# Slot attention with a mixture of experts: the first context load moves from SyncE's queue to GpSimd's

**Trace summary.** How to read it: one execution, slowest core, us unless ns; L and a number is a source line. 1 busy time by engine, 2 the same in 40 slices (tenths; PEclk the granted TensorE clock), 3 DMA queues, 4 the chain that set the end, 5 groups by cost and what they waited for, 6 DMA issues and landing times.

```text
span 121.1 us, 5554 instructions; the slowest of 8 cores (118.5 to 121.1 us)
## 1 busy us (share of the span) xinstructions
PE 98.7 (81%) x1884; PEld 90.3 (75%) x1884; DVE 98.1 (81%) x311; ACT 84.5 (70%) x221; POOL 69.6 (57%) x107
## 2 busy tenths in 40 slices
PE   0043280998799999999999999999897996999991
PEld 0023070787579999999999999998896986999991
DVE  1338889897998888788888999888987568999792
ACT  3025937979999897855869565798873688777930
POOL 5200209397995849897887978798894702005000
PEclk9999999999999999999999999999999589999999
DMA  2699999995000000000000000000000000000000
GB/s 48 133 305 327 307 231 337 417 330 235 0 5 0 5 5 5 0 8 5 0 8 0 5 0 5 8 3 5 3 5 0 5 3 0 8 0 5 19 0 19
DMA packets 2266, 8.50 MB, mean 70 GB/s; under 512 B 384, under 2 KB 960, under 8 KB 1728
## 3 DMA queue, kind: packets, MB, share of 16 engines
q1 hardware_dynamic: 1952, 7.96, 20.9%
q10 hardware_dynamic: 288, 0.20, 0.8%
HBM read 8.05 MB, written 0.11 MB: 67 GB/s over the span
## 4 chain that ended last, share of the span: by engine, by line
PE 58%; issue 12%; POOL 9%; DMA 8%; DVE 5%; ACT 5%; SPq 1%; DVEq 0%; POOLq 0%; ACTq 0%
PE unit_ps L454 9%; PE score_ps L349 8%; DMA ctx_raw<-ctx 8%; PE score_ps L439 7%; PE unit_ps L403 5%; PE unit_ps L368 5%; PE unit_ps L286 5%; PE unit_ps L380 5%; POOL attn L1030 3%; PE unit_ps L392 2%; PE score_ps L357 2%; PE unit_ps L329 2%; PE unit_ps L385 2%; PE unit_ps L395 2%; ACT ctx_cols L687 2%
## 5 line engine op out<-in xcount | busy, mean ns | idle before, releaser
L1030 POOL TENSOR_TENSOR attn<-soft,attn 125x336 f16<-125x336 f32 x24 | 20.4, 856 | 2.8 <-ACT attn L731 2.6
L349 PE MATMUL score_ps<-qk,ctx_cols 128*128 128x56 f16 x432 | 15.0, 189 | 0.9 <-ACT ctx_cols L687 0.7
L349 PEld LDWEIGHTS score_ps<-qk,ctx_cols 128*128 128x128 f16 x432 | 13.8, 98 | 2.3 <-issue 2.2
L994 POOL TENSOR_TENSOR ctx_raw<-ctx_raw,ctx_rstd 128x768 f32<-128x768 f32 x6 | 11.7, 1958 | 5.4 <-DVE ctx_rstd L1159 5.4
L454 PE MATMUL unit_ps<-w_t,hidden 128*128 128x128 f16 x192 | 12.3, 219 | 1.3 <-DVE hidden L1301 1.2
L1220 DVE SCALAR_TENSOR_TENSOR soft<-score_ps,rden 125x336 f32<-125x336 f32 x24 | 12.1, 502 | 0.8 <-DVE rden L1214 0.7
L1210 DVE TENSOR_REDUCE den<-score_ps 125x6 f32<-125x336 f32 x24 | 11.8, 497 | 0.9 <-ACT score_ps L726 0.7
L439 PE MATMUL score_ps<-ycols,w_t 128*128 128x112 f16 x192 | 12.4, 228 | 0.1
L1036 POOL TENSOR_TENSOR w_t<-w_raw,w_t 128x512 f16<-128x512 f32 x10 | 11.6, 1157 | 1.5
L454 PEld LDWEIGHTS unit_ps<-w_t,hidden 128*128 128x128 f16 x192 | 11.0, 98 | 1.8 <-issue 1.5
L286 PE MATMUL unit_ps<-ident,ctx_rows 128*128 128x128 f16 x96 | 9.2, 250 | 3.9 <-ACT ctx_cols L687 3.3
(11 more groups left out here) (136 smaller groups left out, 264.2 us busy)
## 6 DMA issues: line engine op xcount, KB each, us to landing
w_raw<-w1t SPq DMA_DIRECT2D x2, 1024.0 KB, 16.4
w_raw<-w2t SPq DMA_DIRECT2D x2, 1024.0 KB, 20.7
ctx_raw<-ctx SPq DMA_DIRECT2D x2, 768.0 KB, 11.2
ctx_raw<-ctx SPq DMA_DIRECT2D x2, 384.0 KB, 7.1
ctx_raw<-ctx SPq DMA_DIRECT2D x1, 672.0 KB
gru_sb<-gru_wt SPq DMA_DIRECT2D x1, 384.0 KB, 10.4
qkv_sb<-wqkv ACTq DMA_DIRECT2D x1, 192.0 KB, 6.8
x_in<-x SPq DMA_DIRECT2D x1, 112.0 KB, 2.7
```

The lines of the kernel that those rows point to most:

```text
L349: mm = pe.matmul(score_ps[:, 2 * (s % 2) + half, c * SLOTS:(c + 1) * SLOTS], ctx_cols[:, 2 * b + half, cp, c, :], qk[:, qp, b, :], start=( ...
L994: nc.gpsimd.tensor_tensor(rows, rows, ctx_rstd[:, j].unsqueeze(2).to_broadcast([128, HALF, D]), ALU.mult).then_inc(scaled_by_pool, 1)
L1030: nc.gpsimd.tensor_tensor(attn[0:TP, s % ARING, LO, chunks_of(half)], soft[0:TP, s % SRING, chunks_of(half)], attn[0:TP, s % ARING, HI, ch ...
```

**Starting point.**

| what | before |
|---|---|
| time, median of 3 runs (lowest to highest) | 123.35 us (123.02 to 123.56) |
| profiled execution: its own time | 122.77 us |
| profiled execution: span of the slowest core (3) | 121.1 us |
| spans of the 8 cores | 118.5 to 121.1 us |
| mean granted TensorE clock of a core | 0.986 to 1.000 |
| busy: TensorE, VectorE, ScalarE, GpSimd | 81%, 81%, 70%, 57% |
| DMA q1 (SyncE), share of 16 engines | 20.9%, 7.96 MB |
| DMA q10 (ScalarE), share of 16 engines | 0.8%, 0.20 MB |
| loads of 384 KB of the context, issue to landing, median | 7.1 us |

**Computes.**

```python
def xattn(slots, P, ...):
    Pn = P * rsqrt(mean(P * P, -1) + eps) * input_norm_w
    k_proj, v_proj = Pn @ Wk.T, Pn @ Wv.T
    for _ in range(3):
        sn = rmsnorm(slots, slot_norm_w)
        scores = einsum('bkd,bmd->bkm', sn @ Wq.T, k_proj) * SCALE
        attn = softmax(scores, axis=-2)
        attn = attn / (sum(attn, -1) + EPS)
        slots = gru_cell(einsum('bkm,bmd->bkd', attn, v_proj), slots, ...)
    return slots

x = x + xattn(layernorm(x), ctx_1024, ...)
x = x + ffn(layernorm(x), router_w, w1, w2)     # top 2 of 8 experts, gelu
```

**Patch.** SyncE no longer issues the load of the first half of batch 0. GpSimd issues the same load, of the same rows into the same place with the same semaphore, as the first instruction of its program, ahead of its constants.

```diff
+        def first_rows(chunks):
+
+            rows = ctx.rearrange("b t d -> (b t) d")[0:128 * CHUNKS]
+            return rows.rearrange("(p c) d -> p c d", c=CHUNKS)[:, chunks]
...
             sp.dma_start(x_in[:], rows_of(x)).then_inc(x_loaded, DMA)
-            load_ctx(0, slice(0, HALF), ctx_loaded[0])
             load_ctx(0, slice(HALF, CHUNKS), ctx_loaded[1])
             load_ctx(1, slice(0, CHUNKS), ctx_loaded[2])
...
         def _(pool):
             chain = Chain(pool, pool_order)
+            pool.dma_start(ctx_raw[:, 0, 0:HALF], first_rows(slice(0, HALF))).then_inc(ctx_loaded[0], DMA)
```

**Outcome.** Run time went up by 2.1%.

The changed kernel took 125.86 us (median of 4 runs, 125.43 to 126.74), the kernel before 123.20 us in the same rounds: 2.66 us more, a ratio of 1.021 with a 95% interval of 1.016 to 1.026. The profiled execution took 125.74 us; its cores' spans are 121.5 to 124.0 us, and core 1, not core 3, is the slowest. The granted clock is 0.986 to 1.000, as before.

The account below looks back on a forecast made before the run. It took the program's start as bound by the context's landing and ScalarE's and VectorE's order. 123.35 + 0.5 x (-0.9) + 0.5 x 0.8 = 123.3, rounded up to 123.4 us for GpSimd's unpriced issue; range 122.2 to 124.9.

Parts of the forecast that it names:

- The start is bound by the landing and by the fixed order: Program start: context landing and ScalarE's and VectorE's order bind it; most of a shift should reach the end.
- The issue on GpSimd costs nothing there up to 2 us: GpSimd's constants come one issue later, but it later idles 2.11 us, so up to 2 us is free.
- A second queue may fill the engines between 3 and 6 us: Transfer engines, 3 to 6 us: 6 tenths busy at 133 GB/s, room that a second queue may fill.
- the good case: Core 3's start: second half takes first one's place, lands near 8.2 us, gains about 0.9 us; weighted 0.5.
- If the two halves share the engines: Start: both land near 9.2 us, squares 0.4 us later on core 3, at most 0.8 on core 5; weighted 0.5.
- the sum: Whole kernel time: 123.35 + 0.5 x (-0.9) + 0.5 x 0.8 = 123.3 us, rounded up to 123.4.
- The two cases: Start: gain of 0.9 us or loss of at most 0.8 us, each weighted 0.5, claimed to about cancel.
- The strongest way to slower: GpSimd's descriptors start late, first half lands near 10 us, second square 1.2 us later, 124.6 us; no separate chance.
- Batch 1's landing hardly moves: From 6 us: same bytes, engines 9 tenths busy at 305 GB/s, so batch 1's landing should hardly move.

**Why the prediction was wrong.**

The main cause: in a queue of its own the first half of batch 0 no longer stood ahead of the loads behind it. GpSimd's queue moved its first packets at 4.7 to 6.1 us only, and SyncE's queue, where these loads followed the second half, took 48% to 66% of the engines' time from 7 to 9 us, GpSimd's 33% to 46%. The half landed 3.0 us later in the median of the cores (ScalarE's square of it, the first work on the context, started at 10.68 instead of 7.65 us), ScalarE's fixed order moved the squares of both halves and all that follows, and nothing later took it up: 125.86 us against 123.20.

- *The start is bound by the landing and by the fixed order, so a shift there reaches the end.* Right. On core 3 the second square moved by 2.6 us and the span by 2.3; on core 5 by 4.0 and 4.4.
- *The issue on GpSimd costs nothing there up to 2 us.* Right. It took 0.78 us and the constants came 1.3 us later, but on core 3 VectorE still idled 3.75 us for the first sum of squares.
- *A second queue may fill the engines between 3 and 6 us.* Wrong. On no core did GpSimd's queue move anything before 4.6 us, and up to 6 us it moved 0.09 of its 0.39 MB at most.
- *In the good case the second half takes the first one's place and lands near 8.2 us.* It came about so, at 8.6 us on core 3 (7.1 us after an issue at 1.49 us), but it bought nothing: ScalarE squares the first half first and waited 8.15 us for it.
- *If the two halves share the engines, both land near 9.2 us, 0.4 us later on core 3 and at most 0.8 on core 5.* This is the step that failed. It let the moved half share the engines with the second half only, but SyncE's queue does not stop there: the moved half landed 2.4 to 3.9 us after the second one, and the second square came 2.6 us later on core 3 and 4.0 on core 5. With SyncE's loads from batch 1 on held back until the half had landed, its square came at 8.56 us in the median, on core 3 at 8.90, near what the step says (on core 5 at 8.21, still 1.4 us later than before); with them in the queue, at 10.68. Those loads cost 2.1 us, a term that the sum left out. The Trainium skill, DMA: Bandwidth & Descriptors, "Queues, rings and completion order", states that each engine takes turns between the queues that have work; by that rule a load shares with whatever the other queues hold until it has landed, and the trace agrees: from 7 to 9 us on core 3, GpSimd's queue had 42.7% and SyncE's 49.8% of the engines.
- *The two cases cancel.* They did not: the loss was not bounded by the second half's landing, and the gain was closed off by ScalarE's order.
- *The strongest way to slower: GpSimd's descriptors start late, the first half lands near 10 us, the second square is 1.2 us later, 124.6 us.* The way was right in part and its size too small: the half landed at 11.3 us on core 3, and the second square came 2.6 us later. GpSimd's own start does not explain it: with all of SyncE's loads but x held back, the first packets came at 3.3 to 3.5 us and the first square at 7.22 us, no later than before the change.
- *Batch 1's landing hardly moves.* On core 3 it did not (12.1 us before, 12.3 after); on core 1 it went from about 10.3 to 13.8 us. It set nothing: its squares no longer waited.

Losing the first place in the order was not the main cause: with the two halves swapped within SyncE's queue the kernel took 123.83 us, a ratio of 1.003 (0.998 to 1.008). There the swapped half still stood ahead of batch 1.

What share of the loss is GpSimd's late entry and what its turns is settled only in part. The same load from ScalarE's queue, issued at the same time, entered on time and landed together with the second half, as the failed step has it, with its square at 8.64 us in the median: 2.0 us sooner than from GpSimd, but with the projections behind it instead of beside it. Entering on time, or holding the later loads, each took back about 2 of the 3.0 us, so the two costs go together and do not add up. Neither gave the kernel's time back (126.76 and 126.33 us, one run each), since each made another load late. That the landing sets the time is read from the cores: with the later loads held back, the four cores that got batch 1 in time had spans of 120.3 to 120.9 us, against 121.6 to 124.0 in the changed kernel.

**What to carry to other kernels.**

In these runs a place near the front of a queue was a priority over what was issued behind it: ScalarE's first square came at 7.65 us with its half first in SyncE's queue, at 9.01 with it second, and at 10.68 with it in a queue of its own, where it shared with everything that the other queues held and not only with its neighbour. When you price such a move, add the bytes that will be in flight beside it until it lands, and look at when the new queue's first packet can come, not at when it is issued. Check, too, whether the consumer's order lets it use what now comes sooner: here the second half lay waiting because the first was squared first.

**What the runs showed of the hardware.**

- GpSimd's issue of 384 KB took 0.78 us, against 0.41 to 0.46 us of SyncE's and ScalarE's undisturbed ones. With SyncE's loads other than x held back its first packets came at 3.3 to 3.5 us, 1.7 to 2.0 us after the issue began, and it landed 5.3 to 6.0 us after the issue. The Trainium skill, DMA: Bandwidth & Descriptors, "Anatomy of one DMA — SWDGE (gpsimd) path", gives a fit of 2.0 us plus the bytes over 436e3 per us; an estimate by that page is 2.9 us for this load. The measured 5.3 to 6.0 us, at the start of a program on 8 cores and beside x and the projections, decide here.
- With GpSimd's queue in play six of the 8 cores moved less from 7 to 9 us than before, 0.42 to 0.61 MB against 0.62 to 0.67; cores 2 and 6 moved more (0.56 and 0.63 against 0.52 and 0.57). Why is left open.
- ScalarE's queue moved in step with SyncE's. In the four kernels without a load from GpSimd, on every core, its first load landed 0.15 to 0.4 us behind SyncE's first, its second behind SyncE's second, and its third, where it had one, behind SyncE's third, whatever their sizes. So with the half put first in ScalarE's queue, x (112 KB) landed beside it at 5.0 to 7.6 us instead of 3.2 to 3.8, and `small` (8 KB), now second, only behind the second half: on core 3 6.7 us after its issue, against 2.9 us in the kernel before.
